# One GNN, attention and expert kernel on one core: the third weight part of the degree matmul, three clears and the row statistics change engines

## The diff under test

GpSimd multiplies `hot_hi` with the third weight part (new semaphore `s_wp`, for which TensorE also waits), does the clears of the padding and later that of `accb`, and does its `neighbours` operations between batches. ScalarE makes the row statistics with sums accumulated beside a copy and a square, and applies the normalisation nine ticks later than before; VectorE keeps the reciprocal and one multiplication for each block of five tiles. The store of the scales is issued in three pieces, one by SyncE's queue and two by ScalarE's. ScalarE's first conversion no longer waits for a clear.

```diff
@@ -60,6 +60,7 @@
 TK_B = 2
 SIDE = 2
 WP = 3
+WD = 2
 GW = 16
 RG = -(-TA // (16 * GW)) * 16
 RB = 2
@@ -89,7 +90,7 @@
 KV_AT = [20 + i * 18 // 5 for i in range(NT)]
 TICKS = TK_B * len(BATCHES)
 assert KV_AT[-1] + 5 < TICKS and TICKS >= 135 + 14
-T1_AT = [19 + 9 * b for b in range(NB)]
+T1_AT = [21 + 9 * b for b in range(NB)]
 
 
 def size_of(d):
@@ -468,7 +469,7 @@
         l_x = [sem("l_x0"), sem("l_x1")]
         l_t1, l_red, l_dego = (sem(k) for k in ("l_t1", "l_red", "l_dego"))
         s_dig, s_pc, s_st = (sem(k) for k in ("s_dig", "s_pc", "s_st"))
-        s_hh, s_hl, s_hw, s_wc, s_wr, s_dm = (sem(k) for k in ("s_hh", "s_hl", "s_hw", "s_wc", "s_wr", "s_dm"))
+        s_hh, s_hl, s_hw, s_wp, s_wc, s_wr, s_dm = (sem(k) for k in ("s_hh", "s_hl", "s_hw", "s_wp", "s_wc", "s_wr", "s_dm"))
         s_nv, s_nsq, s_nx = (sem(k) for k in ("s_nv", "s_nsq", "s_nx"))
         s_qb, s_rel = sem("s_qb"), sem("s_rel")
         s_dsum, s_rsd, s_flag = (sem(k) for k in ("s_dsum", "s_rsd", "s_flag"))
@@ -623,6 +624,7 @@
                 r = c % RD
                 e.wait_ge(s_hl, c + 1)
                 e.wait_ge(s_hw, c + 1)
+                e.wait_ge(s_wp, c + 1)
                 for h in range(TK_B):
                     for j in range(h * DB // TK_B, min((h + 1) * DB // TK_B, n)):
                         ins = e.matmul(PS[0][0:R, 0:WP * NT], hot_lo[:, r, j // SIDE, :, j % SIDE],
@@ -941,10 +943,8 @@
             e.tensor_scalar(lo_f, hi_f, float(R), None, ALU.mult).then_inc(s_dig, 1)
             e.wait_ge(s_dig, 5)
             e.tensor_tensor(lo_f, src[:, :], lo_f, ALU.subtract).then_inc(s_dig, 1)
-            e.memset(ab[P - W:P, HOT:CLS], 0.0).then_inc(s_pad, 1)
             e.wait_ge(s_wc, 1)
             e.tensor_tensor(wrest, wn[:, 0:TP], wpart[:, 0, 0:TP], ALU.subtract).then_inc(s_wr, 1)
-            e.memset(raw[P - W:P, :, :], 0.0).then_inc(s_pad, 1)
             e.memset(fl[:, :], -1e30).then_inc(s_st, 1)
             e.memset(sv[:, :], 0.0).then_inc(s_st, 1)
 
@@ -953,23 +953,12 @@
                 k = b % 2
                 if n < 0 or b >= NB:
                     return
-                if ph == 0:
-                    e.wait_ge(l_x[k], 16 * loads_of(b + 1, k))
-                    for t in range(LNB):
-                        e.bn_stats(st[0:R, k, t, :], X[0:R, LNB * b + t, 0:D]).then_inc(s_nv, 1)
-                if ph == 1:
-                    e.wait_ge(s_nv, 13 * b + 5)
-                    for t in range(LNB):
-                        e.bn_aggr(mv[0:R, k, t, :], st[0:R, k, t, :]).then_inc(s_nv, 1)
-                if ph == 3:
-                    e.wait_ge(s_nsq, b + 1)
+                if ph == 6:
+                    e.wait_ge(s_nsq, 12 * b + 12)
                     e.reciprocal(rs[0:R, k, :], rs[0:R, k, :]).then_inc(s_nv, 1)
-                if ph == 4:
-                    e.wait_ge(s_nv, 13 * b + 11)
+                if ph == 7:
+                    e.wait_ge(s_nv, 2 * b + 1)
                     e.tensor_tensor(mv[0:R, k, :, 0], mv[0:R, k, :, 0], rs[0:R, k, :], ALU.mult).then_inc(s_nv, 1)
-                if ph == 5:
-                    e.wait_ge(s_nv, 13 * b + 12)
-                    e.tensor_scalar(mv[0:R, k, :, 0], mv[0:R, k, :, 0], -1.0, None, ALU.mult).then_inc(s_nv, 1)
 
             by_run = mins[:, 0:TS].rearrange("p (g r j) -> p g j r", r=GR, j=QT)
             mind = mins[:, TS:TA]
@@ -1143,7 +1132,7 @@
                     e.tensor_tensor(wpart[:, 2, 0:TP], wrest, wpart[:, 1, 0:TP], ALU.subtract).then_inc(s_wr, 1)
                     e.wait_ge(s_wr, 2)
                 e.wait_ge(s_hh, c + 1)
-                for k in range(WP):
+                for k in range(WD):
                     ins = e.tensor_tensor(hot_w[:, r, k, 0:sides], hot_hi[:, r, 0:sides],
                                           digits(wpart[:, k, :]).to_broadcast(of_side), ALU.mult)
                 ins.then_inc(s_hw, 1)
@@ -1156,7 +1145,7 @@
             e.tensor_reduce(fl[0:R, 4:5], deg, AX.X, ALU.max).then_inc(s_st, 1)
             e.wait_ge(s_st, 18)
             e.tensor_scalar(fl[0:R, 3:4], fl[0:R, 3:4], -1.0, None, ALU.mult).then_inc(s_st, 1)
-            e.wait_ge(s_nsq, NB + 1)
+            e.wait_ge(s_nsq, 12 * NB + 1)
             e.reciprocal(scl[0:R, :, 1], scl[0:R, :, 1]).then_inc(s_rsd, 1)
             e.wait_ge(s_rsd, 2)
             e.tensor_tensor(scl[0:R, :, 0], deg, scl[0:R, :, 1], ALU.mult).then_inc(s_rsd, 1)
@@ -1164,7 +1153,6 @@
             e.wait_ge(s_dsum, 2)
             e.tensor_reduce(sv[0:1, 10:14], PS[3][0:1, :].rearrange("p (k m) -> p k m", m=P), AX.X, ALU.max).then_inc(s_st, 1)
             e.tensor_reduce(sv[0:1, 14:15], PS[4][0:1, 0:P], AX.X, ALU.max).then_inc(s_st, 1)
-            e.memset(accb[:, :], 0.0).then_inc(s_hz, 1)
             e.wait_ge(s_st, 22)
             e.tensor_scalar(sv[0:1, 11:12], sv[0:1, 11:12], sv[0:1, 13:14], -1.0, ALU.mult, ALU.mult).then_inc(s_st, 1)
             e.wait_ge(s_st, 23)
@@ -1665,7 +1653,6 @@
         def act_program(e):
             e.wait_ge(l_w, 16)
             e.wait_ge(s_const, 9)
-            e.wait_ge(s_pad, 1)
             e.activation(wpart[:, 0, 0:TP], wn[:, 0:TP], ACT.Copy).then_inc(s_wc, 1)
             e.wait_ge(s_dig, 6)
             e.activation(hi_b[:, 0:TP], hi_f[:, 0:TP], ACT.Copy).then_inc(s_wc, 1)
@@ -1673,17 +1660,42 @@
             e.wait_ge(s_wr, 1)
             e.activation(wpart[:, 1, 0:TP], wrest, ACT.Copy).then_inc(s_wc, 1)
 
+            def unused(t):
+                return PS[(1, 2, 7)[t // 2]][0:R, t % 2 * D:(t % 2 + 1) * D]
+
             def norm_x(n):
+                scaled(n - 9)
                 b, ph = divmod(n, 9)
                 k = b % 2
                 if n < 0 or b >= NB:
                     return
-                if ph == 1:
-                    e.wait_ge(s_nv, 13 * b + 10)
-                    e.activation(rs[0:R, k, :], mv[0:R, k, :, 1], ACT.Sqrt, bias=eps5[0:R, :]).then_inc(s_nsq, 1)
-                for t in {6: (0, 1), 7: (2, 3), 8: (4,)}.get(ph, ()):
+                for t in {0: (0, 1, 2), 1: (3, 4)}.get(ph, ()):
                     if t == 0:
-                        e.wait_ge(s_nv, 13 * b + 13)
+                        e.wait_ge(l_x[k], 16 * loads_of(b + 1, k))
+                        if b:
+                            e.wait_ge(s_nsq, 12 * b)
+                    e.activation(unused(t), X[0:R, LNB * b + t, 0:D], ACT.Copy,
+                                 accum_out=mv[0:R, k, t, 0:1]).then_inc(s_nsq, 1)
+                if ph == 2:
+                    e.wait_ge(s_nsq, 12 * b + 5)
+                    e.activation(mv[0:R, k, :, 0], mv[0:R, k, :, 0], ACT.Copy, scale=-1.0 / D).then_inc(s_nsq, 1)
+                for t in {3: (0, 1), 4: (2, 3), 5: (4,)}.get(ph, ()):
+                    if t == 0:
+                        e.wait_ge(s_nsq, 12 * b + 6)
+                    e.activation(unused(t), X[0:R, LNB * b + t, 0:D], ACT.Square, bias=mv[0:R, k, t, 0:1],
+                                 accum_out=mv[0:R, k, t, 1:2]).then_inc(s_nsq, 1)
+                if ph == 5:
+                    e.wait_ge(s_nsq, 12 * b + 11)
+                    e.activation(rs[0:R, k, :], mv[0:R, k, :, 1], ACT.Sqrt, bias=eps5[0:R, :], scale=1.0 / D).then_inc(s_nsq, 1)
+
+            def scaled(n):
+                b, ph = divmod(n, 9)
+                k = b % 2
+                if n < 0 or b >= NB:
+                    return
+                for t in {0: (0, 1, 2), 1: (3, 4)}.get(ph, ()):
+                    if t == 0:
+                        e.wait_ge(s_nv, 2 * b + 2)
                     row = X[0:R, LNB * b + t, 0:D]
                     e.activation(row, row, ACT.Identity, bias=mv[0:R, k, t, 0:1], scale=rs[0:R, k, t:t + 1]).then_inc(s_nx, 1)
 
@@ -1700,7 +1712,7 @@
                 k = i % 2
                 e.wait_ge(s_kmm, i + 1)
                 if i == 0:
-                    e.wait_ge(s_pad, 2)
+                    e.wait_ge(s_pad, 3)
                 if i >= 2:
                     e.wait_ge(l_kr[k], 16 * loads_of(i - 1, k))
                 e.activation(raw[0:R, k, :], PS[5 + k][0:R, :], ACT.Copy).then_inc(s_krc, 1)
@@ -1714,6 +1726,10 @@
 
             e.wait_ge(s_rsd, 1)
             e.activation(scl[0:R, :, 1], scl[0:R, :, 0], ACT.Sqrt).then_inc(s_nsq, 1)
+            e.wait_ge(s_rsd, 3)
+            roots = t1[:, D:TW].rearrange("(t p) c -> p t c", p=R)
+            for a_, b_ in ((64, WHOLE), (WHOLE, R)):
+                e.dma_start(roots[a_:b_], scl[a_:b_, :, :], allow_slow_non_contiguous=True).then_inc(l_dego, 16)
             e.wait_ge(l_wts, 16 * N_WTS)
             e.wait_ge(s_flag, 1)
             flag = e.value_load(flg[0:1, 0:1], min_val=0, max_val=1)
@@ -1961,6 +1977,12 @@
             e.memset(X[:, :, D:XC], 1.0).then_inc(s_const, 1)
             e.iota(classes, [[1, R], [0, SIDE]], base=0, channel_multiplier=0,
                    allow_small_or_imprecise_dtypes=True).then_inc(s_const, 1)
+            e.wait_ge(s_const, 9)
+            e.memset(raw[P - W:P, :, :], 0.0).then_inc(s_pad, 1)
```

(29 more changed lines are left out.)

## The program it belongs to

```python
xn = _layernorm(x, axis=-1)                                   # x: 6250 x 256
x = x + gnn(xn, edge_index, edge_weight, ...) + mix(xn[None], ...)[0]
x = x + ffn(_layernorm(x, axis=-1)[None], ...)[0]

# inside gnn, E = 206250 edges, sorted by dst
deg_out = segment_sum(edge_weight, src, num_segments=6250)    # the degree stage
deg_in  = segment_sum(edge_weight, dst, num_segments=6250)
norm = edge_weight * rsqrt(deg_out[src] * deg_in[dst] + EPS)
agg = segment_sum((x @ W)[src] * norm[:, None], dst)          # two such layers
```

## Where the time went without the edit

| what | us |
|---|---|
| median of 3 runs (lowest, highest) | 3308.18 (3301.65, 3309.52) |
| the profiled execution: its time, its span | 3310.74, 3308.9 |
| first operation of batch 0 on VectorE (L1136) | 25.74 |
| last weighting on VectorE (L1147) ends | about 426.1 |
| store of the scales on the chain of waits, from its start, length | 429.57, 11.33 |
| first gather of GpSimd | 441.86 |
| VectorE busy in the stretches 30 to 120 us, 150 to 250 us, 250 to 400 us | 89.9, 89.5, 139.1 |
| GpSimd's sixteen `neighbours` operations (L1978 to L1984) run | 118.95 to 154.82 |
| L963 and L972 on VectorE up to 430 us, busy | 4.3, 2.5 |

### One profiled run, no edit

How to read it: one execution, slowest core, us unless ns; L and a number is a source line. 1 busy time by engine, 2 the same in 40 slices (tenths; PEclk the granted TensorE clock), 3 DMA queues, 4 the chain that set the end, 5 groups by cost and what they waited for, 6 DMA issues and landing times.

```text
span 3308.9 us, 46742 instructions
## 1 busy us (share of the span) xinstructions
PE 2786.4 (84%) x14536; PEld 1925.8 (58%) x14536; DVE 1773.0 (54%) x4628; ACT 880.5 (27%) x2855; POOL 1923.9 (58%) x1890
## 2 busy tenths in 40 slices
PE   3677747989898998898976987899889898869998
PEld 3445525666665666665654765666656566536666
DVE  8989946677676776676642442234224242233333
ACT  1121144444444444454430110011002020021221
POOL 0400057777777777777775777777777777700000
PEclk9789978999999998998986998999999999979999
DMA  4232144655555555455468646656664746641221
GB/s 129 88 122 75 62 83 148 198 155 157 193 157 181 165 156 192 152 164 184 141 207 225 174 144 200 219 175 227 208 220 140 242 137 215 185 139 62 76 78 49
DMA packets 219385, 514.82 MB, mean 156 GB/s; under 512 B 62710, under 2 KB 129701, under 8 KB 208039
## 3 DMA queue, kind: packets, MB, share of 16 engines
q0 software_dynamic: 88704, 243.35, 25.5%
q1 hardware_dynamic: 123851, 261.95, 23.5%
q10 hardware_dynamic: 6572, 6.40, 0.6%
HBM read 384.49 MB, written 127.07 MB: 155 GB/s over the span
## 4 chain that ended last, share of the span: by engine, by line
POOL 36%; PE 33%; issue 12%; DVE 11%; DMA 6%; ACT 1%; DVEq 0%; ACTq 0%; SPq 0%; POOLq 0%
POOL ringb L2008 36%; PE ps L728 10%; PE ps L902 5%; PE ps L915 5%; DMA ringb<-t,src 4%; PE ps L702 4%; DVE ab L1147 3%; PE ps L689 3%; DVE ab L1138 2%; PE ps L618 1%; DVE ab L1136 1%; PE ps L628 1%; DMA xb<-in_x 1%; PE ps L835 1%; PE ps L847 1%
## 5 line engine op out<-in xcount | busy, mean ns | idle before, releaser
L2008 POOL DMA_INDIRECT ringb<-t,src x1848 | 1872.9, 1013 | 877.3 <-issue 552.6
L728 PE MATMUL ps<-xb,ab 125*128 125x256 f32 (+1 forms) x4700 | 1194.4, 396 | 15.0 <-issue 12.3
L728 PEld LDWEIGHTS ps<-xb,ab 125*128 125x128 f32 x4700 | 911.2, 198 | 256.3 <-issue 95.4
L702 PE MATMUL ps<-mlb 128*125 128x300 f32 x1260 | 460.4, 457 | 34.0 <-ACT side L1795 19.0
L689 PE MATMUL ps<-ringb,Sb 128*32 128x257 f32 (+1 forms) x3696 | 314.7, 414 | 160.2 <-DMA ringb<-t,src 120.4
L1791 ACT ACTIVATE ab<-ps 125x250 f32 x724 | 293.9, 406 | 446.5 <-PE ps L702 409.0
L702 PEld LDWEIGHTS ps<-mlb 128*125 128x125 f32 x1260 | 223.1, 197 | 174.0 <-issue 88.7
L628 PE MATMUL ps<-ab 128*125 128x150 bf16 x1614 | 162.8, 256 | 148.4 <-DVE ab L1147 148.0
L689 PEld LDWEIGHTS ps<-ringb,Sb 128*32 128x32 f32 x3696 | 74.6, 111 | 332.5 <-DMA ringb<-t,src 142.1
L1348 DVE TENSOR_TENSOR ab<-ab,side 125x50 f32 x724 | 178.0, 246 | 162.5 <-DVE ab L1348 119.7
L628 PEld LDWEIGHTS ps<-ab 128*125 128x125 bf16 x1614 | 147.7, 156 | 196.1 <-issue 195.3
(11 more groups left out here) (248 smaller groups left out, 2583.9 us busy)
## 6 DMA issues: line engine op xcount, KB each, us to landing
ad<-ab SPq DMA_DIRECT2D x42, 1600.0 KB, 9.1
ab<-ad SPq DMA_DIRECT2D x42, 1600.0 KB, 11.9
ringb<-t,src POOLq DMA_INDIRECT x1848
kvd<-mlb SPq DMA_DIRECT2D x50, 256.0 KB, 2.1
kvb<-kvd SPq DMA_DIRECT2D x50, 256.0 KB
x2t<-mlb SPq DMA_DIRECT2D x13, 500.0 KB, 4.9
xb<-x2t SPq DMA_DIRECT2D x13, 500.0 KB, 8.2
xb<-in_x SPq DMA_DIRECT2D x10, 625.0 KB
```

Source lines behind the costliest of these rows:

```text
L702: e.matmul(PS[bank_of(t)][0:R, 0:HR], low[:, slot_of(t), :], high[:, slot_of(t), :], start=True, stop=True).then_inc(s_bld, 1)
L728: ins = e.matmul(PS[dense_bank(L, d)][:, 0:wd], lhs, X[0:R, k, 0:wd], start=k == 0, stop=k == NT - 1)
L2008: e.indirect_dma_start(msg[:, slot * QT + k, 0:width], None, table, bass.IndirectOffsetOnAxis(src[:, t:t + 1], 0)).then_inc(s_g[slot], 16)
```

## Timing with the edit

The kernel now needs 1.6% more time.

The changed kernel took 3359.64 us (median of 8 runs, 3355.10 to 3369.32) against 3307.95 us before (8 runs): ratio 1.0165, 95% interval 1.0150 to 1.0179, that is 51.7 us slower.

A forecast was written before the change was run, and what follows sets the result against it. The prediction took VectorE to bound the degree stage: 134 us of blocking by GpSimd, less 10 us hidden in waits and 89 us saved, gave +35 us, so 3343 us, 1.1% slower, range 3270 to 3420 us.

The forecast's parts named there:

- The price of a turn: Degree stage: each 800-element GpSimd operation blocks VectorE for 1.33 us, at 1.66 ns for an element; 101 times, 134 us.
- the blocking might go by bytes: GpSimd's blocking of VectorE: about 0.67 us a batch, 67 us in all, kernel about 3276 us; chance of over 0.3% faster 0.27.
- most turns fall beside single-input work: Alternative for GpSimd's blocking in the batches: about 67 us in all, kernel about 3276 us; chance of over 0.3% faster 0.27.
- The third weighting as a whole: 101 batches of the degree stage: 134 us of blocking, less 52 us of VectorE work and 10 us hidden, 72 us.
- hide only in VectorE's waits for TensorE: Degree stage: VectorE's 20 us of waits for TensorE hide perhaps 10 us of GpSimd's blocking.
- The savings of the rest: Degree stage without the weighting: 24 us for row statistics, 11 us at batch 0, 2 us for storing scales; 37 us.
- The start: Beginning of the degree stage: without the 6.29 us clear ahead of ScalarE's first conversion, batch 0 begins about 11 us earlier.
- The store: End of the degree stage: dividing the store of the scales may give 2 us.
- The statistics: Row statistics leaving VectorE in the degree stage: 17.2 us and some 7 us for L963 and L972, 24 us saved.
- ScalarE idle enough by its sum of busy time: Degree stage: ScalarE's added work, some 60 us at 0.59 us for each row operation, stays in its idle time.

## Review

### Why the prediction was right in its direction and too small

**The main cause.** A weighting is the multiplication of a batch's one-hot matrix, 128x800 bf16, with one part of the edge weights. Each of the 101 third weightings that went to GpSimd makes VectorE stand still for about 1.3 us (a turn), and it saves VectorE only 0.51 us. With this weighting alone put back on VectorE, and everything else of the change kept, the kernel took 3299.1 us instead of 3359.6 us; moved alone into the kernel before, it cost 64.6 us. The Trainium skill, page "SBUF — State Buffer", section "Who interferes with whom", says that a VectorE instruction with two SBUF inputs contends with a GpSimd instruction that reads SBUF, and not with one that only writes it. The runs agree: with all three weightings on VectorE, a clear of the same size on GpSimd in each batch left the three at 1.53 us, a copy brought them to 2.19 us, a product to 2.86 us.

**The price of a turn: right.** The prediction took 0.85 us from GpSimd's 512-element operations in the trace before, scaled it by elements, and had 1.33 us. Two weightings in the changed kernel take 2.37 us where two quiet ones take 1.03 us, 1.34 us more; beside a product on GpSimd whose result nobody used, three weightings took 2.86 us instead of 1.53, 1.33 us more. Over the whole stage VectorE was busy 434.1 us in the changed kernel and 351.6 us with the third weighting put back. That is 82.5 us more with 52 us of work less, so the turns cost 134 us, as forecast. That the blocking might go by bytes, named as the way to the other side, is refuted: 512 elements of four bytes cost 0.85 us and 800 of two bytes cost 1.33 us. The other way named, that most turns fall beside single-input work, didn't come about either.

**The third weighting as a whole: a little too dear.** Forecast were 134 us of turns, less 52 us for the weighting taken off and 10 us hidden in waits, so 72 us. The runs say 60.5 us (put back alone) and 64.6 us (moved alone). The prediction let a turn hide only in VectorE's waits for TensorE, and those stayed, 19.8 us before and 20.9 us after. A likely reason, which no run tests, is that TensorE became slower too: from 350 to 400 us TensorE's granted clock was 0.93 of full speed before and 0.80 after, a mean between its levels of 1.2 and 2.4 GHz; TensorE was busy 38.3 and 33.9 us of the 50 in that stretch, and 35.8 and 33.9 us in the 50 ahead of it, and its 512-column matmuls of this stage took 824 ns on average instead of 725. The first row is of the kernel before. The second (before) and the third (after) give the stretch, its length, the busy time and count of TensorE, of its weight loads, VectorE, ScalarE and GpSimd, the granted clock, the DMA share and GB/s:

```profile
L618 PE MATMUL ps<-wb,mlb 128*125 128x512 f32 x200 | 118.7, 725 | 6.2 <-ACT mlb L1696 6.1
350.00:400.00 50.00, 38.33 (x288) 26.36 (x288) 45.59 (x75) 7.18 (x17) 0.00 (x0) 0.93 0.18 63
350.00:400.00 50.00, 33.87 (x212) 22.31 (x212) 45.42 (x49) 5.20 (x12) 27.69 (x12) 0.80 0.14 50
```

Waits did hide turns in another sense: with the third weighting put back on VectorE alone, and no turns from it, VectorE waited 46.0 us for TensorE. So 25 of the 134 us took the place of waits that the rest of the change had made. Row statistics and reductions hid turns as well: with the weighting moved alone, the two weightings that follow the row statistics kept 1.03 us. One-input operations of other kinds didn't: a TENSOR_SCALAR of 125x5 elements took 1.49 us instead of 0.15.

**The savings of the rest: the step that failed.** Forecast were 24 us for the statistics, 11 us at the start and 2 us for the store, 37 us. With the third weighting put back on VectorE and the rest of the change kept, the kernel took 3299.1 us against 3307.3 us before, so the rest alone saved 8.2 us.
- The start gave 9.6 us: batch 0 began at 16.12 instead of 25.74 us.
- The store gave nothing that shows: 12.90 us from first issue to first gather instead of 12.67 us, though its issues were over after 2.65 us instead of 4.48. The other runs agree: 11.12 to 11.85 us with the store in three pieces, 10.91 us with it as before. Runs with the same store differ by up to 1.8 us, nearly as much as the 2 us that were forecast.
- The statistics did leave VectorE, but with the third weighting back there its waits for TensorE rose from 19.8 to 46.0 us, 26 us, which is as much as they had cost. The prediction called ScalarE idle enough by its sum of busy time, and that sum was right (60 us forecast, 61 us measured in the changed kernel). It didn't ask what ScalarE would wait for: the statistics stop its program until x has landed (6.37 us at 199.8 us), and behind them stand the evictions that TensorE needs. The trace gives this chain 10.2 us of VectorE's waits. Another 19.0 us stand behind ScalarE's waits for the store of transposed rows, which the kernel before had too (29.2 us there, 27.5 us here, between 130 and 250 us), but which then hardly reached VectorE. Why they reach it now is not shown. A likely reason is that VectorE goes through the batches faster without the statistics and so needs TensorE's results earlier. No run takes these causes apart. 9.6 + 24 - 26 = 8 us agrees with the 8.2 us measured.
- In the full change those waits don't show, since the turns slow VectorE more. There another saving is lost: with the statistics gone, the turns that they hid meet weightings. VectorE's weightings are busy 226.2 us in all, and 211.9 us (209.8 and the last short ones) where only the third weighting was moved: 14 us more. That these are the turns which the statistics hid is an argument from the rows, without a run of its own.

The cost of 60.5 us less the saving of 8.2 us is 52.3 us, and 51.7 us was measured; this must come out so, as both are taken against the same run. Taken apart from it, the weighting moved alone cost 64.6 us, and 64.6 - 8.2 = 56.4 us, so the two parts nearly add up. The forecast of 35 us was 72 - 37. So the turns were sized well, and the error is that 37 us of savings were counted where 8 could be had.

### What to carry to other kernels

Before work is moved from VectorE to GpSimd, look in the trace for a stretch where both run, and read by how much VectorE's two-input operations grow; multiply that by the number of operations and set it against what is saved. Clears could be moved freely here; an operation that reads cost VectorE time unless it fell beside row statistics, a reduction or a wait. When work goes to an engine with idle time, ask what its new instructions wait for and who needs the ones behind them: an in-order engine passes each wait on.

### What the runs showed that I had not expected

- The price goes by elements read, not by bytes. Product of 800 elements (1600 read) 1.33 us, copy of 800 (800 read) 0.66 us, products of 512 (1024 read) 0.85 us: all 0.83 ns for each element read in a partition. The 512-element products read other tiles than VectorE did, so the price isn't that of one shared tile.
- GpSimd can be kept out for long. With the third weighting back on VectorE, one of its 512-element products, which takes 1.4 us in the changed kernel, took 9.34 us beside unslowed weightings:

```profile
269.09 9.34 POOL L2005 TENSOR_TENSOR kvb<-mbuf 112x512 f32<-112x512 f32 x1 [8.21 <-DVE ab L1124]
...
277.75 1.11 DVE L1124 TENSOR_TENSOR ab<-ab,accb 128x800 bf16<-128x800 bf16 x1 [0.22 <-PE ps L629]
```

It ended just after VectorE had paused for TensorE, and the operation after the pause was the first to be slowed (1.11 us instead of 0.56). Why the 800-element product whose result nobody used got its turn in every batch without such a pause stays open.
